# A two-layer graph network on one core: transfers transpose five of eight key blocks, the adjacency is cast in DRAM, queries lie in tile order

## The chip, the cores and the metric

The kernel runs on 1 core of one Trainium2 chip. The metric is the device time of one execution in microseconds (us). Time of the kernel before: median 2885.42 us of 3 runs.

## The reference

`x` is 4096 x 256, `adj` is 4096 x 4096 of zeros and ones, both float32. Layer 1 is masked attention with 8 heads of key size 64, layer 2 a mean over neighbours; each is followed by a residual and a layer norm.

```python
# layer 1, node_matrix = x
eye = jnp.eye(n); adj = jnp.maximum(adjacency_matrix, eye)
q = jnp.einsum('nd,hdk->hnk', node_matrix, Wqs)      # k, v likewise
scores = jnp.einsum('hqk,hmk->hqm', q, k) * kd ** (-0.5)
scores = scores + 0.01 * eye - 1e16 * (1.0 - adj)
att = jax.nn.softmax(scores, axis=-1)
y = jnp.einsum('hqm,hmk,hko->qo', att, v, Wo)
x = layernorm(x + y)
# layer 2, h = x
deg = jnp.sum(adj, axis=1, keepdims=True) + 1e-05
out = ((adj / deg) @ h) @ W_neigh.T + b_neigh + h @ W_self.T + b_self
x = layernorm(x + relu(out))
```

## The kernel before

Everything is written out by hand: each engine has its own stream of instructions, ordered by semaphores, and all DMAs are issued on SP's queue. Float32 factors are split into a high and a low float16 part ("planes"). A tile is 128 rows of queries (T = 32 tiles), a chunk 1024 keys (NC = 4), a block of keys is 512 (NS = 8).

**Prologue.** `x` is transposed by PE (L527), then q and k of all heads are projected in pairs of heads (L542), split by ACT (`stage`, high) and DVE (low), and moved by SP from the two slots of `stage`: q to the DRAM tensor `q_planes` (L280), k to `kstack` (L301). ACT waits on `pair_out` before it writes a slot of `stage` again. Then v is projected (L551) and written over the place of `stage`.

**Layer 1.** 32 tiles of 8 heads; a "slot" is one head's turn in each engine's stream. `g` is the head of the slot, `g1`, `g2` the next two. In a slot:
- PE: `turn` transposes blocks 0 to 3 (chunks 0 and 1) of the probabilities of head g through PSUM, 4 transposes of 128 x 128 each (L587); `scores` makes the four chunks of head g2, 4 matmuls of 512 columns each (L567); `values` and `cross_values` add 64 matmuls (L598 from `probT`, L607 from `crossT`). Head 0 also turns the last tile's output (`turn_att`, L616), head 1 projects it (`project`, L624).
- DVE: `add_mask` (L982) adds the mask to a chunk of scores and takes its maximum; `low` (L994) makes the low plane of a transposed block; `max_of_row`, `sum_row`, `invert_sum`, `keep_head` are small.
- ACT: `exps` (L791) four times, `high` (L803) the high plane of a block from PSUM, `plane_high` (L798) that of chunk 2, `take_low` (L809).
- POOL: `plane_high` (L476) of chunk 3 and two `plane_low` (L482) of chunks 3 and 2; in heads 4 to 6 also the mask of the next tile (`mask_diagonal`, `write_mask`, L462).
- SP: four transposing transfers SBUF to SBUF (L321, L325), 128 x 1024 float16 each, give `crossT`, the transposed planes of chunks 2 and 3. Besides, once per tile: four mask pieces of 512 KB (L267), the diagonal (L270), the tile's store and the next x (L329, L334), and the next tile's queries in eight transfers of 64 KB (L288), 256-byte rows.

The score PSUM has two chunks, so `scores(c)` waits for `add_mask(c - 2)`; `prob` holds two heads, so `add_mask` of head g2 waits until the chunk of head g has been transposed. `EXP_COUNT` says in which order the chunks of exponentials come.

**Layer 2.** A linear phase (L702) makes `gsplit`, the neighbour term's factor as planes, and `self_term`. Then, for each of 32 tiles, 128 rows of the adjacency (2 MB, L415) are loaded, turned to float16 by ACT with their sum as degree (L893), transposed by PE (L723, 32 transposes), moved out of PSUM by ACT (L900) and DVE (L1125), and PE aggregates (L734, 32 matmuls of 512 columns: high and low plane side by side).

## Time and profile before

| | |
|---|---|
| median of 3 runs | 2885.42 us (2883.81 to 2886.1) |
| the profiled execution | 2883.65 us |
| its span in the profile | 2881.9 us |
| granted TensorE clock, mean | 0.999 of full |
| busy, share of the span | PE 99%, weight loads 73%, DVE 78%, ACT 79%, POOL 54% |
| DMA, 16 engines | 73.3% busy, 161 GB/s mean |

Busy is the time in which an engine had an instruction under way. The DMA share is the mean busy share of the core's 16 DMA engines, counted by the time their packets took. The profile names lines as L567; the DMA-issuing queue of SyncE is called SPq.

### The profile page before, as it was taken

What the parts mean: (1) busy time and instruction counts of PE and PEld (TensorE: products, weight loads), DVE (VectorE), ACT (ScalarE), POOL (GpSimd) and SP (SyncE); (2) the same over time, 40 slices, a digit from 0 to 9 for tenths busy, and PEclk for the clock granted to TensorE, in tenths of its full rate; (3) what the DMA queues carried; (4) which work ended last, traced back from release to release, by engine and by line L of the source; (5) the groups of instructions that cost most, each with busy time, mean ns of one, the idle gap of its engine ahead of it and who ended that gap; (6) DMA issues with size and microseconds to landing.
All of it is one profiled execution on the core that took longest, in us unless ns stands there. A gap on an engine that the chain in (4) does not pass through costs nothing.

```text
span 2881.9 us, 82413 instructions
## 1 busy us (share of the span) xinstructions
PE 2846.1 (99%) x27656; PEld 2092.6 (73%) x27656; DVE 2260.5 (78%) x4807; ACT 2285.3 (79%) x3970; POOL 1561.1 (54%) x1094
## 2 busy tenths in 40 slices
PE   8999999999999999999999999999999999999999
PEld 4447777777777777777777777777777777745555
DVE  2358888888888888888888888888888888845555
ACT  3258888888888888888888888888888888846564
POOL 0016666666666666666666666666666666500000
PEclk9999999999999999999999999999999999999999
DMA  6628877777777777777777777777777777755674
GB/s 199 153 51 152 153 157 156 158 154 157 156 156 157 157 156 155 157 156 157 155 157 155 156 156 157 156 156 155 155 156 156 157 156 158 125 188 201 263 258 153
DMA packets 1210881, 462.95 MB, mean 161 GB/s; under 512 B 1162448, under 2 KB 1188304, under 8 KB 1204688
## 3 DMA queue, kind: packets, MB, share of 16 engines
q1 hardware_dynamic: 1210832, 462.33, 73.3%
q8 instruction: 27, 0.44, 0.1%
q14 instruction: 22, 0.18, 0.0%
HBM read 168.56 MB, written 16.78 MB: 64 GB/s over the span
## 4 chain that ended last, share of the span: by engine, by line
PE 93%; SPq 2%; DMA 2%; ACT 1%; POOL 1%; issue 1%; DVE 0%; POOLq 0%; DVEq 0%; ACTq 0%
PE banks L567 29%; PE banks L598 15%; PE banks L607 15%; PE banks L587 14%; PE banks L734 8%; PE banks L542 4%; PE banks L723 2%; PE banks L702 2%; PE banks L624 2%; PE banks L551 1%; SPq L325 1%; DMA flank<-in_adj_dram 1%; SPq L321 1%; POOL prob L482 1%; PE banks L616 0%
## 5 line engine op out<-in xcount | busy, mean ns | idle before, releaser
L982 DVE CUSTOM_DVE_ANT_0 prob<-banks,addmask 128x1024 f32<-128x1024 f32 x1024 | 1245.1, 1218 | 277.7 <-PE banks L567 171.4
L791 ACT ACTIVATE prob<-prob,neg_max 128x1024 f32<-128x1024 f32 x1024 | 1168.5, 1153 | 12.0 <-DVE neg_max L989 12.0
L482 POOL TENSOR_TENSOR prob<-prob,flank 128x1024 f16<-128x1024 f32 x512 | 1095.9, 2140 | 127.1 <-ACT flank L798 89.8
L994 DVE TENSOR_TENSOR probT<-banks,probT 128x512 f16<-128x512 f32 x1024 | 675.5, 681 | 31.5 <-ACT probT L803 31.4
L476 POOL CAST flank<-prob 128x1024 f16<-128x1024 f32 x256 | 265.4, 1037 | 750.6 <-ACT prob L791 747.2
L567 PE MATMUL banks<-kstack,q_hi 128*128 128x512 f16 x2048 | 609.3, 379 | 4.7 <-DVE chunk_max L982 2.7
L567 PE MATMUL banks<-kstack,q_lo 128*128 128x512 f16 x2048 | 609.2, 379 | 0.0
L598 PEld LDWEIGHTS banks<-vstack,probT 128*128 128x128 f16 x8192 | 509.7, 98 | 126.0 <-issue 10.8
L598 PE MATMUL banks<-vstack,probT 128*128 128x128 f16 x8192 | 582.7, 219 | 2.3 <-DVE probT L994 1.9
L803 ACT ACTIVATE probT<-banks 128x512 f16<-128x512 f32 x1024 | 555.2, 597 | 33.4 <-PE banks L587 1.0
L607 PE MATMUL banks<-vstack,crossT 128*128 128x128 f16 x8192 | 541.0, 219 | 4.5 <-DMA crossT<-prob 4.4
L607 PEld LDWEIGHTS banks<-vstack,crossT 128*128 128x128 f16 x8192 | 500.0, 98 | 58.6 <-DMA crossT<-prob 6.1
L587 PE MATMUL banks<-ident,prob 128*128 128x128 f32 x4096 | 533.9, 273 | 1.5 <-ACT prob L791 1.5
L587 PEld LDWEIGHTS banks<-ident,prob 128*128 128x128 f32 x4096 | 438.6, 140 | 1.9 <-ACT prob L791 1.7
L567 PEld LDWEIGHTS banks<-kstack,q_lo 128*128 128x128 f16 x2048 | 200.4, 98 | 241.6
L798 ACT ACTIVATE flank<-prob 128x1024 f16<-128x1024 f32 x256 | 271.6, 1061 | 2.0 <-DMA crossT<-prob 1.9
L809 ACT ACTIVATE row_low<-banks,inv_sum 128x64 f32<-128x64 f32 x256 | 80.4, 314 | 243.0 <-PE banks L598 243.0
L734 PE MATMUL banks<-vstack 128*128 128x512 f16 x1024 | 241.2, 379 | 0.0
L567 PEld LDWEIGHTS banks<-kstack,q_hi 128*128 128x128 f16 x2048 | 177.5, 98 | 74.3 <-DVE chunk_max L982 12.4
L791 ACT ACTIVATION_READ_ACCUMULATOR prob<-prob,neg_max 128x1 f32 x1024 | 208.9, 204 | 0.0
L734 PEld LDWEIGHTS banks<-vstack 128*128 128x128 f16 x1024 | 95.0, 98 | 91.6
L462 POOL TENSOR_SCALAR addmask<-flank 128x1024 f32<-128x1024 f32 x128 | 133.0, 1046 | 33.7 <-DMA flank<-in_adj_dram 23.5
(83 smaller groups left out, 1618.1 us busy)
## 6 DMA issues: line engine op xcount, KB each, us to landing
flank<-in_adj_dram SPq DMA_DIRECT2D x128, 512.0 KB, 4.3
addmask<-in_adj_dram SPq DMA_DIRECT2D x16, 2048.0 KB, 7.7
flank<-in_adj_dram SPq DMA_DIRECT2D x16, 2048.0 KB, 9.3
q_planes<-vstack SPq DMA_DIRECT2D x8, 1024.0 KB, 5.8
q_hi<-q_planes SPq DMA_DIRECT2D x128, 64.0 KB, 2.4
q_lo<-q_planes SPq DMA_DIRECT2D x128, 64.0 KB, 2.3
kstack<-vstack SPq DMA_DIRECT2D x16, 512.0 KB, 8.1
crossT<-flank SPq DMA_TRANSPOSE x512, 3.3
```

What stands on the lines that cost most here:

```text
L476: pool.tensor_copy(high_plane[:, 1, :], prob[:, h % 2, 3 * CHUNK:N]).then_inc(plane_high_ready[1], 1)
L482: pool.tensor_tensor(low_plane(h, i), prob[:, h % 2, first:first + CHUNK], high_plane[:, i, :], ALU.subtract).then_inc(plane_low_ready[i], 1)
L567: mm = pe.matmul(score_ps[c % 2][:, b, :], q[:, h, :], kstack[:, h, c * CHUNK + b * SUB:c * CHUNK + (b + 1) * SUB], start=(part == 0), sto ...
L587: mm = pe.transpose(bank_of(s)[:, b * P:(b + 1) * P], prob[:, h % 2, m * P:(m + 1) * P], ident[:, :])
L598: mm = pe.matmul(av_ps, probT[:, s % NPT, b, part, :], vstack[:, h, s * BS + b, :], start=(s == 0 and b == 0 and part == 0), stop=(s == 2 ...
L607: mm = pe.matmul(av_ps, crossT[:, i, part, b, :], vstack[:, h, CROSS[i] * CB + b, :], start=False, stop=False)
L734: mm = pe.matmul(banks[:, 4 + i, :], adjT[i][:, m * P:(m + 1) * P], gsplit[:, m].rearrange("p s d -> p (s d)"), start=(m == 0), stop=(m == ...
L791: act.activation(cols, cols, ACT.Exp, bias=neg_max[:, h % 2:h % 2 + 1], accum_out=chunk_sum[:, h % 2, c:c + 1]).then_inc(exp_ready, 1)
L798: act.activation(high_plane[:, 0, :], prob[:, h % 2, 2 * CHUNK:3 * CHUNK], ACT.Copy).then_inc(plane_high_ready[0], 1)
L803: act.activation(probT[:, s % NPT, :, 0, :], bank_of(s).rearrange("p (b q) -> p b q", b=BS), ACT.Copy).then_inc(hi_ready, 1)
L982: dve.tensor_tensor_reduce(prob[:, h % 2, cols], score_ps[c % 2].rearrange("p b n -> p (b n)"), addmask[:, cols], 1.0, LOWEST, ALU.add, AL ...
L994: dve.tensor_tensor(probT[:, s % NPT, :, 1, :], bank_of(s).rearrange("p (b q) -> p b q", b=BS), probT[:, s % NPT, :, 0, :], ALU.subtract). ...
```

## The change

**Layer 1.** PE transposes 3 of the 8 key blocks (`TURNED`: blocks 0, 2, 3) instead of 4, each with a PSUM bank and a slot of `probT` of its own. Block 1 (`HALF`) is split in place: ACT writes its high plane (`plane_half`), POOL its low plane (`half_low`), both into the last 512 words of chunk 3 in `prob`, and a fifth transposing transfer per head (`cross_half`) gives `halfT`, which `half_values` uses at the end of the slot. The orders of the slot change: ACT makes all four exponentials of head g1 in slot g, PE and DVE follow; there is one head's skew less. The masks are written in the order of `MASK_COUNT`.

**Queries.** They are stored in DRAM as `q_tiles`, in the order in which a tile needs them: 16 transfers for each quarter of the queries, in pieces of 256 bytes, then a copy inside DRAM doubles them (`q_doubled`). SP waits for that copy before it goes on. A tile's queries come in two transfers with 2 KB per partition. PE's transposes of `x` and the projections of q are interleaved by quarters of `x`.

**Adjacency.** POOL issues six transfers per tile (`cast_adj`, heads 0 to 4 and 7) that cast 128 rows of `adj` into the DRAM tensor `adj16`, float16; before each it waits for the one before (`cast_next`).

**Layer 2.** Transposing transfers bring `adj16` into four buffers `adjT` straight from DRAM; PE has no transposes. The degree comes from two columns of ones in `gsplit` (258 columns high, 256 low, two matmuls per block). The float16 conversion and the copies out of PSUM are gone.

```diff
-    NPE = NS // 2
+    TURNED = (0, 2, 3)
+    NPE = len(TURNED)
     CROSS = (2, 3)
+    HALF = 1
-    EXP_COUNT = {3: 1, 0: 2, 2: 3, 1: 4}
+    EXP_COUNT = {3: 1, 2: 2, 0: 3, 1: 4}
+    MASK_COUNT = {0: 1, 2: 2, 1: 3, 3: 4}
+    CAST_HEADS = (0, 1, 2, 3, 4, 7)
+    CAST_ROWS = (0, 24, 48, 72, 96, 112, P)
...
-                for s in range(2):
-                    sp.dma_start(q_planes[s, j * P:(j + 1) * P, :], stage[:, j % 2, s, :]
-                                 ).then_inc(pair_out[j % 2], 16)
+                tiles = slice(j * T // 4, (j + 1) * T // 4)
+                for h in range(H):
+                    for s in range(2):
+                        sp.dma_start(q_tiles[tiles, h // HH, 0:KD, s, h % HH, :].rearrange("t k n -> k t n"),
+                                     stage[(h % 2) * KD:(h % 2 + 1) * KD, j % 2, s,
+                                           (h // 2) * CHUNK:(h // 2 + 1) * CHUNK].rearrange(
+                                               "k (t n) -> k t n", n=P)).then_inc(pair_out[j % 2], 16)
...
             for i in range(2):
                 sp.wait_ge(pair_out[i], OUT_COUNT[2])
+            for part in range(2):
+                sp.dma_start(q_tiles[:, part, KD:2 * KD].rearrange("t k s h n -> t (k s h n)"),
+                             q_tiles[:, part, 0:KD].rearrange("t k s h n -> t (k s h n)")).then_inc(q_doubled, 16)
+            sp.wait_ge(q_doubled, 32)
...
+            def cross_half(g, h):
+                wait_apart(sp, half_low_ready, g + 1)
+                if later(g, 1):
+                    wait_apart(sp, av_done, g * NAV)
+                sp.dma_start_transpose(halfT[:, :, :, :].rearrange("p s b q -> p (s b) q"),
+                                       half_planes(h).rearrange("p s n -> p (s n)")).then_inc(half_crossed, 16)
...
+            for i in range(NT):
+                sp.dma_start_transpose(adjT[i], adj16_rows[i]).then_inc(adjT_loaded[i], 16)
+            def next_adj(quad, i):
+                sp.wait_ge(agg_done, NT * quad + i + 1)
+                sp.dma_start_transpose(adjT[i], adj16_rows[NT * quad + i + NT]).then_inc(adjT_loaded[i], 16)
...
+            def cast_adj(t, k):
+                rows = slice(CAST_ROWS[k], CAST_ROWS[k + 1])
+                pool.dma_start(adj16_rows[t][rows, :], adj_rows[t][rows, :], max_dma_last_dim=8192
+                               ).then_inc(adj_cast, 16)
+            def cast_next(t, k):
+                wait_apart(pool, adj_cast, 16 * (t * NCAST + k + 1))
+                if k + 1 < NCAST:
+                    cast_adj(t, k + 1)
+                elif not isinstance(t, int) or t + 1 < T:
+                    cast_adj(t + 1, 0)
...
+            def half_low(g, h):
+                wait_apart(pool, half_high_ready, g + 1)
+                planes = half_planes(h)
+                pool.tensor_tensor(planes[:, 1, :], prob[:, h % 2, HALF * SUB:(HALF + 1) * SUB], planes[:, 0, :],
+                                   ALU.subtract).then_inc(half_low_ready, 1)
...
+            def aggregate(t, i):
+                hi, lo = banks[:, 4 + 2 * (i % 2), 0:DW], banks[:, 5 + 2 * (i % 2), 0:D]
+                for m in range(T):
+                    pe.matmul(hi, adjT[i][:, m, :], gsplit[:, m, 0:DW], start=(m == 0), stop=(m == T - 1))
+                    mm = pe.matmul(lo, adjT[i][:, m, :], g_lo[:, m, :], start=(m == 0), stop=(m == T - 1))
+                mm.then_inc(agg_done, 1)
...
+            def plane_half(g, h):
+                act.wait_ge(exp_ready, g * NC + EXP_COUNT[0])
+                act.wait_ge(plane_low_ready[1], g + 1)
+                act.activation(half_planes(h)[:, 0, :], prob[:, h % 2, HALF * SUB:(HALF + 1) * SUB], ACT.Copy
+                               ).then_inc(half_high_ready, 1)
...
+                if c == 0 and later(g, 2):
+                    wait_apart(dve, half_low_ready, g - 1)
+                if c == 3 and later(g, 2):
+                    wait_apart(dve, half_crossed, 16 * (g - 1))
```

## Rows read from the trace of the kernel before

**Rows 1.** The page's first part: busy time, share and instructions of each engine.
```profile
PE 2846.1 (99%) x27656; PEld 2092.6 (73%) x27656; DVE 2260.5 (78%) x4807; ACT 2285.3 (79%) x3970; POOL 1561.1 (54%) x1094
```

**Rows 2.** The page's chain that ended last, shares by engine.
```profile
PE 93%; SPq 2%; DMA 2%; ACT 1%; POOL 1%; issue 1%; DVE 0%; POOLq 0%; DVEq 0%; ACTq 0%
```

**Rows 3.** Stretches: slots of heads 0, 3, 4 of a tile, sum of eight.
```profile
core 0: us, PE busy (x) PEld busy (x) DVE busy (x) ACT busy (x) POOL busy (x), PEclk, DMA share, GB/s
1000.83:1010.05 9.22, 9.22 (x103) 7.34 (x101) 7.71 (x17) 8.20 (x14) 4.47 (x4) 1.00 1.01 196
...
1029.35:1038.14 8.79, 8.79 (x100) 6.88 (x97) 7.99 (x18) 7.82 (x14) 5.33 (x4) 1.00 0.65 127
1038.14:1046.92 8.78, 8.78 (x99) 6.87 (x97) 7.92 (x17) 7.82 (x14) 7.26 (x9) 1.00 0.67 134
...
sum 72.44, PE 72.44 PEld 56.98 DVE 62.72 ACT 63.19 POOL 48.73; mean PE 9.05 PEld 7.12 DVE 7.84 ACT 7.90 POOL 6.09
```

**Rows 4.** DMA queue and issues in the tile 1000.83:1073.27.
```profile
q1 hardware_dynamic: 36722, 11.28, 77.4%
...
crossT<-prob SPq DMA_TRANSPOSE x17, 3.1
crossT<-flank SPq DMA_TRANSPOSE x16, 3.2
```

**Rows 5.** Timeline of PE, head 3: start us, us, line, operation.
```profile
1029.35 1.48 PE L587 MATMUL banks<-ident,prob 128*128 128x128 f32 x12
1030.67 0.59 PE L567 MATMUL banks<-kstack,q_hi 128*128 128x512 f16 x2
1031.10 0.59 PE L567 MATMUL banks<-kstack,q_lo 128*128 128x512 f16 x2
```

**Rows 6.** Groups by line: busy us, mean ns of one, idle before.
```profile
L482 POOL TENSOR_TENSOR prob<-prob,flank 128x1024 f16<-128x1024 f32 x512 | 1095.9, 2140 | 127.1 <-ACT flank L798 89.8 <-POOL flank L476 1.4
L994 DVE TENSOR_TENSOR probT<-banks,probT 128x512 f16<-128x512 f32 x1024 | 675.5, 681 | 31.5 <-ACT probT L803 31.4
...
L803 ACT ACTIVATE probT<-banks 128x512 f16<-128x512 f32 x1024 | 555.2, 597 | 33.4 <-PE banks L587 1.0
...
L798 ACT ACTIVATE flank<-prob 128x1024 f16<-128x1024 f32 x256 | 271.6, 1061 | 2.0 <-DMA crossT<-prob 1.9
```

**Rows 7.** The line L321, a transposing transfer: issue in ns, landing in us.
```profile
L321 SPq DMA_TRANSPOSE crossT<-flank x512: 1230/1238/2442, 199.2 to 2516.3; - x171
...
DMA to landing us min/median/max: 3.0/3.3/5.4
```

**Rows 8.** Stretches of large loads (2534 to 2544 us) and of kstack's copies.
```profile
138.00:140.00 2.00, 2.00 (x6) 0.91 (x5) 0.00 (x0) 0.00 (x0) 0.00 (x0) 1.00 0.99 234
...
2534.00:2538.00 4.00, 3.95 (x7) 1.92 (x8) 0.09 (x1) 0.72 (x3) 0.00 (x0) 0.57 1.14 414
2538.00:2544.00 6.00, 5.96 (x19) 2.74 (x18) 3.14 (x9) 3.03 (x9) 0.00 (x0) 1.00 1.02 433
```

**Rows 9.** Layer 2: timeline of PE, and the stretch 2610 to 2860 us.
```profile
2613.00 1.89 PE L734 MATMUL banks<-vstack 128*128 128x512 f16 x8
2614.73 0.61 PE L723 MATMUL banks<-prob,vstack 128*128 128x128 f16 x8
2615.17 1.89 PE L734 MATMUL banks<-vstack 128*128 128x512 f16 x8
...
2610.00:2860.00 250.00, 250.00 (x1842) 141.43 (x1841) 135.75 (x345) 151.59 (x143) 0.00 (x0) 1.00 0.66 244
```

**Rows 10.** Prologue: timeline, chain, and line L288 (issue ns min/median/max).
```profile
9.69 1.97 PE L527 MATMUL banks<-ident,vstack 128*128 128x128 f32 x8 [1.12 <-DMA vstack<-in_x_dram]
...
16.58 1.10 SPq L260 DMA_DIRECT2D wreg<-in_L_gnn_Wks_dram  x1
...
22.84 110.15 PE banks L542 x256
...
147.57 41.48 PE banks L551 x96
...
L288 SPq DMA_DIRECT2D q_hi<-q_planes x128: 598/620/1404, 87.6 to 2448.6; - x128
```

More of the change, by code:

```diff
@@ L251, in _, with load_x @@
         def _(sp):
-            for i in range(4):
+            def load_x(i):
                 sp.dma_start(x_all[:, i * T // 4:(i + 1) * T // 4, :],
@@ L258, in _ @@
                              ).then_inc(wq_loaded, 16)
+            for i in range(1, 4):
+                load_x(i)
             for c in range(DC):
@@ L531, in _ @@
[L531 to L547 removed]
+            QT = T // 4
@@ new lines, in project_x, with queries @@
+            def project_x(w, n, j, m):
+                for c in range(DC):
+                    mm = pe.matmul(banks[:, n, :], w[:, c, 2 * j:2 * j + 2, :].rearrange("p h k -> p (h k)"),
+                                   xT_all[:, c, m * SUB:(m + 1) * SUB], start=(c == 0), stop=(c == DC - 1))
+                mm.then_inc(kv_filled, 1)
+            def queries(i):
+                pe.wait_ge(xT_emptied, 4 * i + 4)
+                for k in range(8):
+                    n = 8 * i + k
+                    if n >= 4:
+                        pe.wait_ge(kv_lo, n - 3)
+                    project_x(wq, 4 + n % 4, k // 2, 2 * i + k % 2)
@@ L548, in _ @@
+            turn_x(0)
+            turn_x(1)
+            pe.wait_ge(wq_loaded, 16 * DC)
+            for i in range(4):
+                queries(i)
+                if i < 2:
+                    turn_x(i + 2)
+            pe.wait_ge(wkv_loaded, 16 * 2 * DC)
+            n = PAIRS * NS
+            for j in range(PAIRS):
+                for m in range(NS):
+                    pe.wait_ge(kv_lo, n - 7)
+                    project_x(wk, n % 8, j, m)
+                    n += 1
             for t in range(T):
@@ L601, in values, with half_values @@
+            def half_values(g, h):
+                pe.wait_ge(half_crossed, 16 * (g + 1))
+                for b in range(BS):
+                    for part in range(2):
+                        mm = pe.matmul(av_ps, halfT[:, part, b, :], vstack[:, h, HALF * BS + b, :],
+                                       start=False, stop=(b == BS - 1 and part == 1))
                 mm.then_inc(av_done, 1)
@@ L740, in _ @@
-            pe.wait_ge(hT_ready, T)
-            pe.wait_ge(ident16_ready, 1)
-            for k in range(4):
-                turn_adj(0, 0, k)
-            pe.wait_ge(g_lo_ready, T)
-            def pair(t2, first=False, last=False):
-                for i in range(2):
-                    t = 2 * t2 + i
-                    for k in range(4):
-                        if not (last and i == 1):
-                            turn_adj(t + 1, 1 - i, k)
-                        if k == 0 and not first:
-                            pe.wait_ge(neigh_ready, t - 1)
-                        aggregate(t, i, k)
@@ L756, in _ @@
-            pair(0, first=True)
-            with pe.Fori(1, T // 2 - 1) as t2:
-                pair(t2)
-            pair(T // 2 - 1, last=True)
+            def aggregate(t, i):
[4 more added lines that the diff above has]
+                mm.then_inc(agg_done, 1)
@@ new lines, in _, with quad_of @@
+            pe.wait_ge(g_lo_ready, T)
+            pe.wait_ge(ones_ready, 1)
+            def quad_of(quad, first=False):
+                for i in range(NT):
+                    t = NT * quad + i
+                    pe.wait_ge(adjT_loaded[i], 16 * (quad + 1))
+                    if not (first and i < 2):
+                        pe.wait_ge(neigh_ready, t - 1)
+                    aggregate(t, i)
+            quad_of(0, first=True)
+            with pe.Fori(1, T // NT) as quad:
+                quad_of(quad)
@@ new lines, in high_planes @@
+            def high_planes(p):
+                for k in range(NS):
+                    n = p * NS + k
+                    act.wait_ge(kv_filled, n + 1)
+                    if k == 0 and p >= 2:
+                        act.wait_ge(pair_out[p % 2], OUT_COUNT[p // 2])
+                    act.activation(stage[:, p % 2, 0, k * SUB:(k + 1) * SUB],
+                                   banks[:, 4 + n % 4 if p < PAIRS else n % 8, :], ACT.Copy,
+                                   scale=SCALE if p < PAIRS else 1.0).then_inc(kv_hi, 1)
@@ L819, in slot @@
                 g1, h1, _ = head(t, h, 1)
-                if live(g):
-                    exps(g, h, 2)
-                if live(gb):
-                    high(gb, 3)
-                if h == 1 and later(t, 1):
-                    take_turned(t - 1)
-                if live(g):
-                    plane_high(g, h)
-                    exps(g, h, 1)
                 if live(gb):
```

457 lines of the change are left out of this document (181 added, 276 removed).

## The prediction

> **What bounds the kernel now.** I read the page's first two parts, then the chain, then stretches. TensorE (PE) is busy 99% of the span [rows 1], and 93% of the chain that ended last is PE work [rows 2]. Cutting the span into stages gives three: a prologue to 190 us (projections), attention from 190 to 2527 us, layer 2 from 2594 us on. In attention the stretches of single heads show PE busy for all of a slot: 8.79 us for a plain head, at a granted clock of 1.00, and 72.44 us for a tile of eight (heads 0 and 1 carry the tile's output projection) [rows 3]. DVE has 62.7 and ACT 63.2 busy in 72.44, POOL 48.7 [rows 3]. So PE sets the pace, and what takes matmuls off it is worth its full time until the next engine, or the transfers, stop keeping up. Those are the thing to watch: the 16 DMA engines are busy 77% of a tile [rows 4], more than POOL and nearly as much as the others.
>
> **Attention: what goes.** Of 16 float32 block transposes per head 12 stay. The PE timeline has 12 of them from 1029.35 to the next group at 1030.67, 1.32 us [rows 5]: 0.11 each. Four fewer for each of 256 heads: 256 x 0.44 = 112.6 us. The value matmuls stay 64 a head, the score matmuls 16. A plain slot becomes 8.35 us, a tile 72.44 - 3.52 = 68.92 us, if PE stays the bound.
>
> **Attention: what the other engines get.** ACT loses one eviction of 512 columns (0.60 us) and gains the high half plane, also 512 columns; a copy of 1024 takes 1.06 [rows 6], so 0.5 to 0.6: no change, 7.8 of 8.35 us a slot. DVE loses one subtraction (0.68 [rows 6]): 8.0 becomes 7.3. POOL gains half_low: half of a 2.14 us subtraction [rows 6], 1.07 us. In the head with the diagonal it has 7.26 us now [rows 3], so 8.3, and with the issue of a cast it is over 8.35 there; other heads give that back. What POOL delivers late is the low half plane; DVE's mask add of chunk 0 two heads on waits for it (new), behind it on DVE queue low(g, 1) and the next adds, and PE's third score group waits for those. Laid out on the slot, half_low ends about 1.1 us into the next slot, and PE would notice from about 3. The new waits of SP (half_low_ready, av_done of the whole head) hold only transfers of the next head, which are not due yet.
>
> ACT's order is new: all four exponentials of the next head lie inside this slot. From the first high plane (0.6 us into the slot, after one group of four transposes) it has 3 evictions, 4 exponentials, two copies, some 7.4 us, then take_low, which can't start before PE's last matmul. That leaves some 0.4 us in a slot; head 0, with the 0.6 us take_turned against 0.44 us on PE, runs over by a little. I put the losses from this tightness at 0 to 1.5 us a tile, and take 0.8: 25 us in all.
>
> **Attention: the transfers.** A tile now takes 77.4% of 72.44 = 56.1 us of all 16 engines [rows 4]. A plain head (4 transposing transfers and a 64 KB load) has 0.65 x 8.79 = 5.7 us [rows 3], so 1.39 us each; SP spends 1.24 us issuing one [rows 7]. The tile's window has 33 of them [rows 4]: 45.9 us, and 10.2 for the rest. After: 40 x 1.39 = 55.6. The rest loses about 1 us, since the queries come as 2 KB rows in 2 transfers instead of 256-byte rows in 8. The cast reads 2.1 MB a tile, as much as the four mask loads; from 433 GB/s (5 us [rows 8]) to the rate of these loads between transposes (under 2 us per 512 KB: 7 us), plus 1.05 MB written (2 to 3 us). Sum: 55.6 + 9.2 + 5 to 10 = 70 to 75 us against a PE tile of 68.9. That would be over the limit if a share of 1.00 were one. But the share counts time that packets are under way, and stretches at 1.02 to 1.14 are there with twice the bytes [rows 8]; bytes asked for are about 15.5 MB in 69 us, 225 GB/s (cast counted by its reads), against 196 in head 0's slot [rows 3], where PE lost nothing. A transposing transfer lands 3.0 to 3.3 us after its issue begins [rows 7]; in the new order it has about 2.5 us to spare before PE needs it. I take it that the engines carry this, barely, with the 25 us above covering it.
>
> The trace shows nothing of transfers issued by POOL. The Trainium skill's page "DMA: Bandwidth & Descriptors" (Issuing engines are not separate DMA queues) says that they run on the same 16 engines and interleave with SP's: by that rule the cast adds to the 56 us rather than running beside them. No run here shows it yet.
>
> Attention: -112.6 + 25 = **-88 us** (-113 to +66, see the second rival).
>
> **Layer 2.** A group of 8 transposes and 8 aggregations takes 2615.17 - 2613.00 = 2.17 us, of which the transposes 0.44 [rows 9]; 32 tiles, of four groups each, 8.68 us a tile. After: 64 matmuls of 258 and 256 columns. A 512-column one goes through in 0.216 (two in 0.43 [rows 5]), so 0.109: 7.0 us a tile. 32 x (8.68 - 7.0) = 54 us saved, if adjT comes in time. A tile is 1 MB of transposed transfer: 4 x 1.24 = 5.0 us of issue, 4 x 1.39 = 5.6 us of engines, and the 0.4 us store: under 7.0. These read SBUF, the new ones DRAM; the 256-byte pieces of wk come from DRAM at 1.10 us of issue per 1024 [rows 10], no slower. DVE and ACT have 136 and 152 us busy in 250 [rows 9] and lose their copies. The casts are all done long before. **-54 us** (-57 to +60).
>
> **Prologue.** This gets longer. First, the start: x's second quarter is there at 9.7 us [rows 10]; with wq between, queries begin at about 14.5 instead of 22.8 [rows 10], with 4 us of transposes still to do: quarters of queries are ready at 28, 44, 60, 74 instead of 38 and on to 78. Each is then stored by 16 transfers of 512 pieces of 256 bytes. Issue: 0.60 us at 256 pieces and 1.10 at 1024 [rows 10], so some 0.8: 13 us a quarter (bounds 9.6 and 22, the latter if a written piece costs twice a transposed one). Last store landed at 90 (to 118). Then 8.4 MB are copied inside DRAM, and SP waits for that, with load_q and all kstack copies queued behind: 19 us at 433 GB/s, twice that if reads and writes add up [rows 8]; I take 26. So SP goes on at 116 (109 to 157). Stage has two slots: the key pairs 2 and 3 (14 us each) wait for the copies of pairs 0 and 1 (four of 512 KB at 234 GB/s, 9 us a pair [rows 8]), and V waits for the last copy: 116 + 12 + 14 + 14 + 11 = 167, against 147.6 now [rows 10]. That is +20; with stores at 22 us a quarter +47; at the far ends +13 and +88. A PE that stood idle also starts slow: a granted clock of 0.57, so the lower level of 1.2 GHz for most of the time, in the 4 us after 7 half-idle ones [rows 8]: 2 us. I take **+33 us**.
>
> On the stores the Trainium skill, "DMA: Bandwidth & Descriptors" (Specifications), asks for 512 bytes or more and says that below this the engine reads, modifies and writes. No row of the trace writes such pieces to DRAM; by that rule the +47 is the better figure, and the whole 14 us later.
>
> **The sum.** The profiled execution took 2883.65 us for a span of 2881.9, so 1.75 lie around it; the median of the runs, 2885.42, is 1.8 above. 2883.65 - 88 - 54 + 33 = 2774.7: forecast **2775 us**.
>
> **Rivals.**
> 1. All is hidden: a tile at 68.9 and a prologue at +15: 2883.65 - 112.6 - 54 + 15 = 2732. For it: PE lost nothing at a share of 1.01. Against: ACT's 0.4 us. Chance 0.13.
> 2. The transfers become the bound, and it is slower. If the engines can't pass a share of 1.00 over a whole tile, the tile takes what its transfers take, 74.5 us: 32 x (74.5 - 72.44) = +66 in place of -88: 2929. Place: PE before cross_values and half_values, DVE before its adds. It decides from a tile of 73.1 us, where 21 us lost in attention eat what layer 2 and the prologue leave. For it: the sum of 70 to 75, and the unknown cost of the casts. Against: stretches over 1.00. Chance 0.20. (The page's rule on issuing engines, above, speaks for this rival.)
> 3. The prologue at its far end, stores and doubling slow: +88: 2830. Chance 0.14.
> 4. Transposing out of DRAM is slow, 10.5 us a tile in layer 2 instead of 7.0: +58 in place of -54: 2887. Chance 0.08.
> 5. The forecast, 2745 to 2805: 0.45.
>
> **How the numbers follow.** Rival 4 in milder and harder forms gives 0.01 to faster, 0.03 to no change and 0.04 to slower. So faster, with the forecast and rivals 1 and 3, has 0.73; within 0.2% (6 us, about what a measurement can tell from no change) 0.03; slower, with rival 2, 0.24. The range of 8 in 10 leaves out the top of rival 2: 2725 to 2905.
>
> **What would show it.** In the changed profile: transposes of keys x3072 at 0.11 us, a plain slot of 8.35 us with PE full; if PE waits on transposed transfers and the DMA share of a tile is at 1.0, rival 2. ACT with almost no idle and high planes as PE's releaser: ACT's tightness. V's first matmul at 167, and SP idle until the doubling lands. Layer 2 at 7.0 us a tile; PE waiting on adjT there: rival 4. I would be wrong mostly by the price of the cast, which no row shows.

## The result, and the profile after

The changed kernel takes 3250.09 us (median of 4 runs, 3247.6 to 3254.12) against 2885.59 for the kernel before: a ratio of 1.1266 with an interval of [1.1249, 1.1282]. The forecast was 2775, in a range of 2725 to 2905. The profiled execution has a span of 3250.6 us.

The page of the changed kernel, its busy times, queues and chain:
```profile
PE 2846.0 (88%) x26632; PEld 2081.6 (64%) x26632; DVE 2071.4 (64%) x4453; ACT 2141.8 (66%) x3862; POOL 1947.1 (60%) x1542
...
q1 hardware_dynamic: 1581040, 504.30, 85.0%
q0 software_dynamic: 11264, 33.57, 8.3%
q8 instruction: 288, 4.72, 0.6%
...
PE 35%; SPq 18%; issue 17%; DMA 15%; POOL 10%; ACT 4%; POOLq 1%; DVE 0%; ACTq 0%; DVEq 0%
```
PE was 99% busy and 93% of the chain [rows 1, 2]. Now it has 1024 matmuls fewer, the same busy time, and only 35% of the chain. Two things stand out: transfers and SP's issues hold a third of the chain, and "issue" holds 17%, time in which an engine waits for nothing that the profile shows. Queue q8, which brings instructions, moved 288 packets; in the kernel before it was this:
```profile
q8 instruction: 27, 0.44, 0.1%
```
The waits of the changed kernel (engine, line, releaser: us in total, times, longest) say where PE stands:
```profile
PE banks L699 <- DMA crossT<-prob: 150.8, 123, 3.9
...
PE banks L671 <- issue: 97.5, 29, 4.1
PE banks L653 <- issue: 95.9, 29, 4.6
```
The loop over tiles runs 30 times (tiles 1 to 30), so it jumps back 29 times, and both waits for "issue" come 29 times. The timeline of PE around one jump:
```profile
1501.96 0.61 PE L691 MATMUL banks<-vstack,halfT 128*128 128x128 f16 x8
...
1505.54 1.09 PE L671 MATMUL banks<-ident,prob 128*128 128x128 f32 x8 [2.97 <-issue]
...
1510.43 3.60 PE L653 MATMUL banks<-kstack,q_sb 128*128 128x512 f16 x8 [3.80 <-issue]
```
PE stops for 2.97 us, does eight transposes, stops for 3.80 us, and then needs 3.60 us for eight score matmuls, which take 1.72 at full clock (two in 0.43 [rows 5]). The profile shows nothing that either group was waiting for. The granted clock of those microseconds, after the two idle stretches:
```profile
1510.40:1514.00 3.60, 3.57 (x9) 1.45 (x10) 1.32 (x4) 0.00 (x0) 1.11 (x1) 0.50 0.82 259
```
That is 0.50, the lower of the clock's two levels, 1.2 GHz.

**A ledger.** The line that transposes a tile's attention output runs once a tile, so its first and last start cut every span into three: up to the first, 31 tiles, and the end. The line in the kernel before, then in the changed one:
```profile
L616 PE MATMUL banks<-ident,wreg x128: 272/273/327, 279.3 to 2525.8; 128*128 128x128 f32 x128
```
```profile
L708 PE MATMUL banks<-ident,wreg x128: 272/273/330, 305.0 to 2941.2; 128*128 128x128 f32 x128
```
A tile takes (2525.8 - 279.3) / 31 = 72.47 us before and 85.04 after. The same cut for every kernel of this study (us; start is the prologue, tile 0 and most of the head behind it, end is the last tile's projection and layer 2):
```
kernel             start   tile   end    span    time (median or one run)
before             279.3   72.47  356.1  2881.9  2885.59
after              305.0   85.04  309.4  3250.6  3250.09
e1_after_fill30    306.5   76.14  308.6  2975.5  2976.23
e2_before_fill90   277.0   77.52  360.5  3040.6  3045.72
e2_before_fill55   278.7   72.35  358.9  2880.5  2882.18
g1_layer2_only     284.5   74.10  308.0  2889.6  2893.52
c1_early_casts     286.9   74.38  310.4  2903.2  2905.06
h1_layer1_only     300.7   70.35  361.7  2843.2  2840.74
h1_fill0           294.2   80.23  361.8  3143.0  3155.87
x1_thin_casts      301.6   72.08  309.8  2845.9  2847.43
x2_thin_masks      304.8   75.71  309.4  2961.2  2962.77
h2_q_planes        279.7   73.55  361.9  2921.5  2923.44
b1_loads_later     294.4   70.15  359.7  2828.8  2833.98
b2_doubling_last   280.6   70.39  360.5  2823.3  2823.87
```
From before to after: +25.7 at the start, 31 x 12.57 = +389.7 in the tiles, -46.7 at the end, together +368.7, which is the difference of the spans. Layer 2 and the prologue are near what was forecast; the tiles are the question.

### The profile page after: what moved, and what is told of

The parts are those of the page before. It is cut to its first block, busy times and chain, and to the rows that moved or that the text cites. A ratio compares the mean times of both kernels' runs of the same rounds, so it can differ in the third digit from the quotient of the medians.

```text
span 3250.6 us, 84532 instructions
## 1 busy us (share of the span) xinstructions
PE 2846.0 (88%) x26632; PEld 2081.6 (64%) x26632; DVE 2071.4 (64%) x4453; ACT 2141.8 (66%) x3862; POOL 1947.1 (60%) x1542
## 4 chain that ended last, share of the span: by engine, by line
PE 35%; SPq 18%; issue 17%; DMA 15%; POOL 10%; ACT 4%; POOLq 1%; DVE 0%; ACTq 0%; DVEq 0%
DMA crossT<-prob 12%; PE banks L653 9%; SPq L354 7%; SPq L350 6%; POOL prob L543 5%; PE banks L699 5%; PE banks L671 4%; PE banks L798 4%; PE banks L799 3%; PE banks L682 3%; ACT prob L857 3%; SPq L360 2%; PE banks L608 2%; POOL flank L537 2%; PE banks L790 2%
## 5 line engine op out<-in xcount | busy, mean ns | idle before, releaser
L653 PE MATMUL banks<-kstack,q_sb 128*128 128x512 f16 x4096 | 1075.3, 398 | 100.8 <-issue 95.9
L653 PEld LDWEIGHTS banks<-kstack,q_sb 128*128 128x128 f16 x4096 | 392.2, 101 | 459.8 <-issue 165.0
L876 ACT ACTIVATE probT<-banks 128x512 f16<-128x512 f32 x768 | 450.7, 587 | 262.9 <-PE banks L671 252.1
L1033 DVE TENSOR_TENSOR probT<-banks,probT 128x512 f16<-128x512 f32 x768 | 523.8, 682 | 130.4 <-ACT probT L876 112.9
L671 PE MATMUL banks<-ident,prob 128*128 128x128 f32 x3072 | 460.1, 283 | 107.2 <-issue 97.5
L682 PEld LDWEIGHTS banks<-vstack,probT 128*128 128x128 f16 x6144 | 414.6, 99 | 131.5 <-issue 9.9
L682 PE MATMUL banks<-vstack,probT 128*128 128x128 f16 x6144 | 475.2, 221 | 1.6 <-DVE probT L1033 1.6
L549 POOL TENSOR_TENSOR prob<-prob 128x512 f16<-128x512 f32 x256 | 296.6, 1158 | 146.4 <-ACT prob L871 146.3
L871 ACT ACTIVATE prob<-prob 128x512 f16<-128x512 f32 x256 | 158.3, 618 | 12.4 <-POOL prob L543 11.9
L691 PE MATMUL banks<-vstack,halfT 128*128 128x128 f16 x2048 | 158.7, 221 | 3.1 <-DMA halfT<-prob 2.8
L691 PEld LDWEIGHTS banks<-vstack,halfT 128*128 128x128 f16 x2048 | 126.5, 99 | 6.8 <-DMA halfT<-prob 6.3
```

The source lines that it names most:

```text
L549: pool.tensor_tensor(planes[:, 1, :], prob[:, h % 2, HALF * SUB:(HALF + 1) * SUB], planes[:, 0, :], ALU.subtract).then_inc(half_low_ready, 1)
L653: mm = pe.matmul(score_ps[c % 2][:, b, :], q_sb[:, h // HH, part, h % HH, :], kstack[:, h, c * CHUNK + b * SUB:c * CHUNK + (b + 1) * SUB], ...
L671: mm = pe.transpose(bank_of(k)[:, b * P:(b + 1) * P], prob[:, h % 2, m * P:(m + 1) * P], ident[:, :])
L682: mm = pe.matmul(av_ps, probT[:, k, b, part, :], vstack[:, h, TURNED[k] * BS + b, :], start=(k == 0 and b == 0 and part == 0), stop=False)
L691: mm = pe.matmul(av_ps, halfT[:, part, b, :], vstack[:, h, HALF * BS + b, :], start=False, stop=(b == BS - 1 and part == 1))
L876: act.activation(probT[:, k, :, 0, :], bank_of(k).rearrange("p (b q) -> p b q", b=BS), ACT.Copy).then_inc(hi_ready, 1)
```

## Experiments

**1. Is TensorE's program fetched again at every jump?** PE's part of the compiled kernel is a list of 64-byte instructions; the places below are counted in that list, not read from a profile. The tile loop of the kernel before is 1633 of them from number 2521 on, that of the changed kernel 1606 from number 2493 on: shorter, but shifted. The test moves the changed loop to a later place by idle transposes ahead of everything (two instructions each, less one in all) and leaves the loop as it is.
```diff
             pe.wait_ge(const_ready, 1)
+            for _ in range(30):
+                pe.transpose(banks[:, 7, 0:P], ident[:, :], ident[:, :])
```
In the changed kernel, 30 of them (loop from number 2552):

> The changed kernel with 30 more transposes of the identity into an unused bank at PE's very start, where it waits for x anyway (60 instructions, a load and a matmul each). Nothing else moves but the place of PE's tile loop in its instruction stream. The compiled loop has 1606 instructions; its first one goes from number 2493 to 2552, in blocks of 256 from 0.74 of block 9 to the end of block 9. Theory F (refetch): in the changed kernel the loop touches one block too many to stay resident, so that each jump back fetches it anew: 9.6 us of each tile (two waits of PE without a releaser, 3.2 and 3.8 us, and matmuls at the lower clock after them). With the loop moved it touches one block fewer once the program's preamble is counted, the 288 instruction packets fall to about 30, and 29 x 9.6 = 280 us go: 2970 us. Rival D (the transfers are the bound, at a share of 1.0, and the waits only take up time that PE would lose to them later): the waits go and the time stays within 3230 to 3260 us, or falls by less than 80 us. Rival I (the waits come from something else at the start of a tile): 3250 us and 288 packets.

Measured: 2976.23 us, ratio to before 1.0303 [1.0285, 1.032]. Thirty extra operations make the changed kernel 274 us faster, near the 2970 of the refetch theory. The rival that expected the time to stay, because the transfers would fill the gap, is out. From its page, and the line that is the tile's clock:
```profile
q8 instruction: 28, 0.46, 0.1%
```
```profile
L710 PE MATMUL banks<-ident,wreg x128: 272/273/327, 306.5 to 2666.9; 128*128 128x128 f32 x128
```
The waits for "issue" at the jump are gone, and the 260 packets too: 9 for each of 29 jumps, of 4.26 MB / 260 = 16 KB, so 256 instructions each. A tile takes 76.14 us, 8.90 less. That is a mean over 31 tiles; over the 29 jumps it is 31 x 8.90 / 29 = 9.5 us for each, of which PE stands still for (97.5 + 95.9) / 29 = 6.7.

The same in the kernel before, with 90 (loop from 2700) and 55 (loop from 2630; the expectation says 2631):

> The kernel before with 90 such transposes at PE's start: its loop of 1633 instructions moves from number 2521 to 2700. Theory F: it now touches one block too many, instruction packets rise from 27 to about 288, and each of 29 jumps costs two fetches. The transfers are less loaded here, so 2 to 4 us each and some time at the lower clock: 5 to 9 us a tile, 2885 + 145 to 260 = 3030 to 3145 us, of which up to 5 us are the added transposes. Rival I: 2885 to 2892 us.

> The kernel before with 55 such transposes: the loop starts at number 2631 and still touches the smaller number of blocks. Theory F: no refetch, 27 instruction packets, 2883 to 2890 us. If it is the added instructions themselves that cost, half of what the 90 cost.

Measured: 3045.72 us with 90, ratio 1.0546 [1.0524, 1.0567]; 2882.18 us (one run) with 55. The page and a wait of the one with 90:
```profile
q8 instruction: 289, 4.73, 0.7%
```
```profile
PE banks L600 <- issue: 86.6, 29, 3.5
```
With 55 the packets are 27. So the kernel before, changed in nothing but its loop's place, loses 160 us, and moved less far it loses nothing: it is the place and no part of the change. Places 2521, 2552 and 2630 keep the loop, 2493 and 2700 don't. One reading fits all five: blocks of 256 instructions, some 39 to 66 instructions that the runtime puts ahead of the kernel's own, and a loop that stays while it touches at most 7 blocks and is fetched anew where it touches 8. The count ahead is inferred from these five places, not read off, and the reading leaves one thing open: a loop in 8 blocks fetches 9 packets a jump, one more than it touches. Every other kernel below has its loop at 2521 (g1, c1) or 2552 and moves 27 or 28 packets, but for h1_fill0 in experiment 4.

The Trainium skill, "Runtime: NRT & Kernel Launch" (Instruction fetch mechanics), says that TensorE has room for 2048 instructions, filled in blocks of 256 (16 KB), and that a taken branch whose target is not in the current window of 2 pages makes a fetch. The traces agree on the 16 KB, and on a fetch at the jump for the loops at 2493 and 2700. They differ on the window: the loops at 2521, 2552 and 2630 jump back by more than 1600 instructions, over six blocks, and fetch nothing at 29 jumps (27 or 28 packets in the whole span).

**2. The parts alone.** g1 is the kernel before with the casts and the new layer 2, its attention unchanged:
```diff
+            def cast_adj(t, k):
+                rows = slice(CAST_ROWS[k], CAST_ROWS[k + 1])
+                pool.dma_start(adj16_rows[t][rows, :], adj_rows[t][rows, :], max_dma_last_dim=8192
+                               ).then_inc(adj_cast, 16)
...
-                sp.dma_start(adj32[i], adj_rows[2 * t2 + i + 2]).then_inc(adj1_loaded[i], 16)
+                sp.dma_start_transpose(adjT[i], adj16_rows[NT * quad + i + NT]).then_inc(adjT_loaded[i], 16)
```

> The kernel before with the adjacency part of the change alone: POOL's casts into DRAM during attention and layer 2 without transposes; queries and the transposing transfers of layer 1 as before (4 a head, no halfT), and PE's loop at the same place. Layer 2 showed 52 us less in the changed kernel. Theory T (it is the fifth transposing transfer that overfills the DMA engines): the casts fit beside four, attention stays at 2337 us or gains up to 20 us, total 2835 to 2855 us. Rival C (the casts are what the engines can't carry): attention grows by 60 us and more, total 2890 to 3000 us.

Measured: 2893.52 us, ratio 1.0018 [1.0009, 1.0028]. The end is 48 us shorter, as foreseen, and the casts take it back: 1.63 us a tile, 51 us over 31. Its queues and PE's largest wait, in the stretch 1000 to 1500 us and over the span:
```profile
q1 hardware_dynamic: 249052, 76.85, 75.6%
q0 software_dynamic: 2384, 7.15, 11.4%
```
```profile
PE banks L637 <- DMA crossT<-prob: 37.7, 34, 3.1
```
The engines are 87% busy, not full, and PE waits 37.7 us for transposed blocks where the kernel before waits 4.4. These waits are not spread out. 31 of the 34, 34.3 us in all, fall at one place, once a tile, late in the slot of head 7. Around one of them (start us, us):
```profile
1164.57 0.56 POOL L487 DMA_DIRECT2D adj<-in_adj_dram  x1
1164.69 1.23 SPq L330 DMA_TRANSPOSE crossT<-prob  x1
...
1169.51 1.07 PE L637 MATMUL banks<-vstack,crossT 128*128 128x128 f16 x16 [1.02 <-DMA crossT<-prob]
```
POOL issues the cast of head 7, SP issues a transposing transfer 0.12 us later, and PE gets its blocks 4.8 us after that, where such a transfer lands in 3.4 us at the median. So 34.3 / 31 = 1.11 of the 1.63 us come from this one meeting; that another place for the cast would save them is not shown.

h1 is the other half: the changed attention and prologue, with the aligned loop of experiment 1, no casts, and the old layer 2:
```diff
-                if h in CAST_HEADS and later(t, 0):
-                    cast_next(t, CAST_HEADS.index(h))
...
-                sp.dma_start_transpose(adjT[i], adj16_rows[NT * quad + i + NT]).then_inc(adjT_loaded[i], 16)
+                    sp.dma_start(adj32[i], adj_rows[2 * t2 + i + 2]).then_inc(adj1_loaded[i], 16)
```

> The layer 1 part of the change alone, with PE's loop moved as in e1: five transposing transfers a head, query tiles and the new orders of the engines, but no casts; layer 2 as in the kernel before. A tile took 72.5 us before, 76.1 with all of the change and the loop moved. Theory O (the DMA engines are the bound, and casts of 8.9 us of their time a tile are what overfills them): without casts 67 to 70 us of transfers stand against 68.9 of PE, the tile falls to 69 to 71 us, total 2885 + 17 (prologue) - 45 to 110 = 2790 to 2857 us. Rival P (POOL and ACT are the bound by the new half planes and the new order): the tile stays at 75 to 76 us, total 2980 to 3010 us.

Measured: 2840.74 us, ratio 0.984 [0.9823, 0.9856]: faster than before. Its busy times in 1000 to 1500 us, its queue there, and over the span the largest waits of ACT and PE on transposed blocks:
```profile
1000.00:1500.00 500.00, 493.30 (x5324) 381.67 (x5322) 410.23 (x883) 451.30 (x804) 409.63 (x298) 1.00 0.97 190
```
```profile
q1 hardware_dynamic: 309406, 95.24, 96.6%
```
```profile
ACT flank L874 <- DMA crossT<-prob: 125.7, 116, 4.5
...
PE banks L677 <- DMA crossT<-prob: 37.5, 35, 3.4
```
PE is 99% busy again, and heads 2 to 5 take 8.35 or 8.36 us each, as forecast. But SP's own transfers already fill 96.6% of the engines: 0.966 x 70.35 = 68.0 us a tile. A tile's casts are 0.117 x 76.14 = 8.9 us in e1 (share below), and they cannot be added to that without the tile growing.

**3. Do the casts' bytes do it?** With e1 as the base, x1 leaves the casts as many as they are but copies two rows in each; the other rows of the copy of the adjacency are left out, and layer 2 transposes the first bytes of the adjacency itself in its place. x2 keeps the casts and makes POOL's masks 32 columns wide from tile 1 on instead of 1024, so the rest of each mask is left out: the rival, that POOL's work is what is late.
```diff
-                rows = slice(CAST_ROWS[k], CAST_ROWS[k + 1])
+                rows = slice(CAST_ROWS[k], CAST_ROWS[k] + 2)
```
```diff
-                mask = pool.tensor_scalar(addmask[:, cols], landing[:, c % 3, :],
+                few = CHUNK if isinstance(t, int) and t == 0 else 32
+                mask = pool.tensor_scalar(addmask[:, c * CHUNK:c * CHUNK + few], landing[:, c % 3, 0:few],
```

> e1 with casts of 2 rows instead of 16 or 24: as many DMAs, the same waits and issues of POOL, but a tenth of the bytes. Layer 2 transposes the raw bytes of the adjacency instead of the cast one, at the same size, so its sums are others; that is the part of the computation that is changed. Theory O: bytes are what costs, so the tile is that of h1, 69 to 71 us (total 2975 - 32 x 5 to 7 = 2750 to 2815 us). Rival W (POOL's wait for a cast and its 0.54 us issue delay the planes): 75 to 76 us a tile, total 2960 to 2980 us.

> e1 with masks of 32 columns instead of 1024 for all tiles but the first (the rest of the mask is left from tile 0; the loads are the same): takes 4 x 1.0 us a tile off POOL, in heads 5 and 6 where PE loses most. Theory O: the tile stays above 74.5 us. Rival M (POOL is late in the mask heads, and its planes start the transfers late): heads 5 and 6, 1.1 and 1.7 us over PE's own time, lose that, and the tile falls to 73 to 74 us; total 2880 to 2910 us.

Measured (one run each): x1 2847.43 us, x2 2962.77. The queues in 1000 to 1500 us, of e1 and then of x1:
```profile
q1 hardware_dynamic: 283633, 87.94, 89.0%
q0 software_dynamic: 2352, 7.01, 11.7%
```
```profile
q1 hardware_dynamic: 301227, 93.21, 95.1%
q0 software_dynamic: 1344, 0.69, 2.0%
```
In e1 the two shares add up to 1.007: the tile takes what its transfers take (0.890 x 76.14 = 67.8 us for SP's, 8.9 for the casts, 76.7 in all). With thin casts the tile falls by 4.06 us to 72.08, above the 69 to 71 that were foreseen and far from the rival's 75 to 76. POOL's masks are worth 0.43 us of a tile. So of the 5.79 us by which casts lengthen h1's tile 4.06 are bytes; 1.73 stay with 192 casts of two rows, and go to their issue on POOL and their small packets, which no run parts.

c1 tried to lighten the casts in the kernel with less traffic: g1 with ten tiles' casts in the prologue, and four casts of 88 rows in all in the later tiles.
```diff
-    CAST_HEADS = (0, 1, 2, 3, 4, 7)
-    CAST_ROWS = (0, 24, 48, 72, 96, 112, P)
+    CAST_HEADS = (2, 3, 4, 7)
+    CAST_ROWS = (0, 24, 48, 64, 88)
```

> g1 (the adjacency part alone, 2893 us: casts cost 1.6 us a tile, 51 us, and layer 2 gives 52 back) with 10 of the 32 tiles cast by POOL during the prologue, where the engines are less than half busy, and four casts of 88 rows a tile instead of six of 128 rows, in heads 2, 3, 4 and 7, which load no mask. Theory O: the cost follows the share, with a threshold, so it falls to 0.3 to 0.8 us a tile; the prologue may lose up to 10 us to the copies of kstack: 2840 to 2875 us. Rival W (it is POOL's wait and issue that cost): 1.1 us a tile, 2865 to 2885 us.

Measured: 2905.06 us, ratio 1.0062 [1.0045, 1.0079], a miss for both theories: a third fewer bytes, and a tile of 74.38 instead of 74.10. Its casts' share was 7.7% against 11.4%. In the kernel with four transposing transfers a head it is thus not the total of bytes that costs. c1 keeps a cast in head 7, of 24 rows like g1's there, and its trace shows g1's wait at the same place:
```profile
1169.33 0.56 POOL L489 DMA_DIRECT2D adj<-in_adj_dram  x1
1169.47 1.23 SPq L331 DMA_TRANSPOSE crossT<-prob  x1
...
1174.29 1.07 PE L632 MATMUL banks<-vstack,crossT 128*128 128x128 f16 x16 [1.03 <-DMA crossT<-prob]
```
It comes 31 times again, 39.3 us in all where g1 has 34.3. So the trace points at which cast meets which transfer; no run moves that cast alone.

**4. The jump with full engines.** h1 with its 30 transposes taken out again, so that the loop stands at 2493, where the changed kernel has it:

> h1_layer1_only without the 30 extra transposes in front, so that TensorE's loop stands where it stands in the changed kernel; no casts in it. Refetch theory (where the loop's 1606 instructions lie decides whether they are fetched again at every jump, and the fetch waits behind the transfers): about 290 instruction packets instead of some 30, TensorE waiting for "issue" once a tile, and a tile longer by between 5.05 us (the early shift of the kernel before, transfer share 78%) and 8.90 us (the changed kernel, engines full): 70.35 + 5.05 to 8.90 = 75.4 to 79.3 us, so 2841 + 31 x 5.05 to 8.90 = 2997 to 3117 us, likeliest near 3060 as the transfers stand at 97%. Rival (the stall at the jump needs the casts, which hold the queues): within 10 us of h1's 2840.7.

Measured: 3155.87 us, ratio 1.0939 [1.0921, 1.0958]; the tile is 80.23, 9.88 longer than h1's and above the upper bound of 8.90. Waits and instruction packets:
```profile
PE banks L647 <- issue: 87.0, 29, 3.8
PE banks L675 <- DMA crossT<-prob: 82.1, 53, 3.2
PE banks L629 <- issue: 56.6, 29, 2.4
```
```profile
q8 instruction: 287, 4.70, 0.6%
```
The casts have no part in it. The fetch itself costs (87.0 + 56.6) / 29 = 4.95 us a jump; the matmuls behind it at the lower clock, and 82.1 us of waits for transposed blocks where h1 had 37.5, are part of the rest, which I have not divided further. The place costs 5.05 us a tile where the transfers fill 78% of the engines (e2), 8.90 and 9.88 where they fill 97% and more. For each of the 29 jumps that is 5.4, 9.5 and 10.6 us, and the stop of PE alone is 86.6 / 29 = 2.99 in e2, 6.7 in the changed kernel and 4.95 here.

**5. The order of the queries, alone.** h2 is h1 with the queries kept and loaded as before.
```diff
-                sp.dma_start(q_sb[:, part].rearrange("p s h n -> p (s h n)"),
-                             q_tiles[t, part].rearrange("k s h n -> k (s h n)")).then_inc(q_loaded[part], 16)
+                for s, q in enumerate((q_hi, q_lo)):
+                    for half in range(2):
+                        sp.dma_start(q[half * KD:(half + 1) * KD, part * HH:(part + 1) * HH, :],
...
```

> h1_layer1_only with the queries kept and loaded as in the kernel before (two planes of rows, eight loads of 64 KB a tile, no doubling); nothing left out. Theory A (the tile order of the queries gives nothing in the loop and costs the prologue): q1's share times the tile is 56.7 us in the kernel before and 68.0 us in h1, 11.3 us apart, while eight more transposing transfers alone account for 8 x 1.24 to 1.39 = 9.9 to 11.1 us, so the order of the queries saves nothing; the prologue's 17 us come back: 2824 us, 2815 to 2832. Rival B (the loads in 256-byte pieces and SP's six more issues of 0.65 us a tile cost where the engines are 97% busy): a tile longer by 1 to 2 us, 2855 to 2886 us.

Measured: 2923.44 us, ratio 1.0128 [1.0111, 1.0145], slower than h1 by 83 us, though its start is 21 us shorter. Both theories undersized it: the tile is 3.20 us longer. The engines are no reason, 0.924 x 73.55 = 68.0 us, the same as in h1. The chain in 1000 to 1500 us, and the line that issues the loads (issue in ns); then the same line in h1:
```profile
by line: SPq L353 18.4%; SPq L349 16.2%; issue 14.2%; SPq L359 7.2%; SPq L316 6.4%; DMA crossT<-prob 6.4%; POOL prob L520 5.6%; PE banks L630 4.0%; ACT prob L866 4.0%; PE banks L676 2.6%; POOL flank L514 1.7%; PE banks L659 1.6%; SPq L294 1
...
L316 SPq DMA_DIRECT2D q_hi<-q_planes x128: 598/616/747, 82.4 to 2495.2; - x128
```
```profile
L314 SPq DMA_DIRECT2D q_sb<-q_tiles x64: 332/337/530, 117.0 to 2416.6; - x64
```
SP issues 8 x 0.61 = 4.9 us of loads a tile instead of 2 x 0.34 = 0.7, on the queue that carries 40 transposing transfers at 1.24 = 49.6 us, and 48% of the chain is now SP's issue. The loss sits in heads 5 and 1, 1.8 and 0.9 us longer than in h1, where PE waits for transposed blocks. In h1 the order of the queries is needed, then: it pays 3.2 us a tile. The run changes the number of loads and the size of their pieces together, so that it is the issue that costs rests on the chain and on the equal engine time; and with the casts in, it was not tried.

**6. The prologue.** In h1 SP waits for the doubling of the queries in DRAM ahead of the copies of the keys. b1 moves the wait and the two loads behind those copies, b2 the doubling too. The cut is from b2, against the kernel before:
```diff
+            for j in range(PAIRS):
+                for s, ready in enumerate((kv_hi, kv_lo)):
+                    sp.wait_ge(ready, (PAIRS + j + 1) * NS)
+                    for e in range(2):
+                        sp.dma_start(kstack[s * KD:(s + 1) * KD, 2 * j + e, :],
+                                     stage[e * KD:(e + 1) * KD, j % 2, s, :]).then_inc(pair_out[j % 2], 16)
             for i in range(2):
                 sp.wait_ge(pair_out[i], OUT_COUNT[2])
             for part in range(2):
...
```

> h1_layer1_only with the wait for the doubled queries and the first two loads of queries moved behind the copies of the keys on SP. Theory (SP's queue stands 27.7 us behind the doubling in DRAM, and the key copies that free the staging buffer stand behind it): keys no longer wait for it, V starts some 15 to 28 us earlier than 165, and the time is 2813 to 2826 us. Rival (the doubling holds the 16 engines, so the key copies behind it land no earlier): under 5 us gained, 2836 to 2841 us.

> b1_loads_later with the doubling of the queries in DRAM itself issued behind the copies of the keys, not only the wait for it. Theory (the engines work through the doubling before the key copies that are issued behind it: in b1 the first key copies took 34.9 us to land where later ones took 8.7): the key copies land in 9 us, V starts at 142 to 148 us, as in h2, the doubling's 28 us lie beside V's 41.5 us, scores start near 186, and the time is 2834 minus 12 to 16: 2818 to 2822 us. Rival (the scores now wait for the doubled queries, since doubling and load end after V): V starts near 145, but PE waits before its first score, and the time stays at 2828 to 2836.

Measured: b1 2833.98 us, ratio 0.9821 [0.9804, 0.9837]; b2 2823.87 us, ratio 0.9777 [0.9761, 0.9793], the fastest of all. The chain from 85 us on, of h1, b1 and b2:
```profile
89.32 27.70 DMA q_tiles<-q_tiles
...
162.08 41.48 PE banks L615 x96
```
```profile
91.79 34.91 DMA kstack<-vstack
...
157.80 41.48 PE banks L616 x96
```
```profile
132.91 8.56 DMA kstack<-vstack
142.91 41.48 PE banks L615 x96
185.79 1.91 PE banks L631 x8
```
In b1 the wait on SP is gone, but the copies land 34.9 us after their issue: the engines do the doubling first. So the rival was mostly right: V starts 4.3 us earlier and not 15 to 28, and the time is 6.8 us better. In b2 V starts at 142.91 instead of 162.08 and the scores at 185.79, with no wait for the doubled queries. The time is 17 us better than h1's by the medians, 20 by the profiled executions, and the start 20. Both runs lie just outside what their theories gave (2813 to 2826 and 2818 to 2822).

## Why the prediction was wrong, point by point

**Direction and size.** The forecast missed by 475 us. By the runs: the refetch at the jump 274 (after against e1); tiles of 76.14 instead of the forecast's 69.7, 32 x 6.4 = 205; the prologue 16 less than taken. 2775 + 274 + 205 - 16 = 3238, 12 short of the result; 7 of these are layer 2, which gave 47 instead of 54. The tiles alone turn the direction: e1, without the refetch, is still 3% slower than before.

**What bounds the kernel: right, and one thing not looked at.** PE set the pace, and the transfers were named as what would stop keeping up. The step that is missing from the sum is the fetch of PE's instructions at the loop's jump, put at nothing without a reason: it measured 274 us. No step asked where PE's instructions come from. The queue that brings them stood on the page of before, with 27 packets over the whole span and nothing to attract attention, and the ledger of PE's instructions would have shown a loop of 1633 near the size that stays. No rival covered it, and it is the larger half of the miss.

**Attention, what goes: right.** h1 has heads of 8.34 to 8.36 us against 8.35 forecast. The 25 us for tightness: h1's tile is 70.35 against 68.92 for pure PE, 1.4 us a tile or 46 us, above the 0.8 taken and inside the 0 to 1.5. Most of it sits in head 6 (9.54 us against 8.35), where PE waits 1.0 us a tile for transposed blocks, not for ACT as argued; head 7 has 8.59. Head 1 with 10.16 is near its own work, 68.92 - 8.78 - 6 x 8.35 = 10.04. POOL's work is hardly late, by x2: 0.43 us of a tile in all.

**The transfers: the step that failed.** "I take it that the engines carry this, barely" is where the forecast went wrong in what the change does. The sum before it was nearly right: 64.8 us forecast for SP's own transfers and 68.0 measured in h1, 5 to 10 for the casts and 8.9 measured. The sum of 70 to 75 is really 76.7, and the argument that set it aside, that stretches at 1.02 to 1.14 existed [rows 8], confused a peak over a few microseconds with a rate for a tile. Over 500 us no kernel here shows more than 1.01. Nor was the rate reached that the forecast asked for: its 15.5 MB a tile in 69 us are 225 GB/s, in e1's 76.14 us they are 204. Of e1 (the 190 GB/s count a cast by what it writes):
```profile
1000.00:1500.00 500.00, 467.39 (x4874) 352.50 (x4873) 382.90 (x809) 409.52 (x736) 392.93 (x309) 0.99 1.01 190
```
Rival 2 is what happened to e1: 76.14 us a tile against its 74.5, 2976 against its 2929. It had a chance of 0.20 with an arithmetic that already pointed to it, which should have made it the forecast. The rule of the Trainium skill, "DMA: Bandwidth & Descriptors" (Issuing engines are not separate DMA queues), is borne out: q0's 11.7% come on top of q1's 89.0%.

**The queries: costed at nothing in the loop.** "The rest loses about 1 us" counted engine time. What the order of the queries brings is, by h2, issue time on SP, 4.2 us a tile, worth 3.2 us where SP carries 40 transposing transfers. SP was named as busy with 1.24 us an issue [rows 7], and its sum over a tile was never made.

**Layer 2: right.** -54 forecast; after's end is 46.7 us shorter, g1's 48.1. A tile of 1 MB is issued in 4.67 us and lands in 6.7, and PE is not held. PE's stretch of the changed kernel, and the issuing line:
```profile
3050.00:3200.00 150.00, 150.00 (x1349) 131.21 (x1347) 58.79 (x189) 16.12 (x42) 0.00 (x0) 1.00 0.76 166
```
```profile
L449 SPq DMA_TRANSPOSE addmask<-adj x14: 4523/4669/4986, 3022.8 to 3201.3; - x14
...
DMA to landing us min/median/max: 6.6/6.7/7.9
```
The working, four issues of 1.24 and four of 1.39 us of engines, gave 5.0 and 5.6. Rival 4 (10.5 us a tile) did not come.

**Prologue: the mechanism right, the size too large.** V was forecast at 167 and starts at 165.01; the doubling was taken at 26 us and took 27.95. From the changed kernel's chain:
```profile
92.31 27.95 DMA q_tiles<-q_tiles
...
165.01 41.48 PE banks L637 x96
207.90 1.92 PE banks L653 x8
```
The scores start 17.4 us later than before; +33 stood 13 above V's +20, to allow for slow stores and a slow clock. Those were not slow: 64 stores in 56.5 us, 0.88 each, 0.65 of it issue. On the Trainium skill's "DMA: Bandwidth & Descriptors" (Specifications), that pieces under 512 bytes are read, modified and written: the +47 that hung on it did not come. But the pieces are not free. The queue over the stores, 33 to 89 us of the changed kernel:
```profile
q1 hardware_dynamic: 32204, 8.00, 66.8%
```
0.668 x 56 us for 8.00 MB is 214 GB/s for full engines, half of the 433 of large loads [rows 8]. It did not show in the time because SP's issue was slower. Whether a read ahead of each write is the reason no run here tells.

## What to carry to other kernels

Before shortening a loop on TensorE, look at the packets of the instruction queue and at where the loop lies among blocks of 256 instructions; a few idle operations ahead of it were worth 8% of the time here, and a faster loop (h1) lost all its gain, and 9% more, by standing at 2493 instead of 2552. Where a change moves work from an engine to the transfers, make two sums over a whole period, the engines' share and the issuing queue's time, and believe them when they pass the period; short stretches above 1.00 prove nothing. A long copy that nobody needs at once should be issued behind the short ones that somebody waits for, since waiting later for it is not enough.

## What the runs showed of the hardware that was not expected

- A loop of 1606 to 1633 instructions on PE stays or is fetched whole at each jump, by its place alone: 27 or 28 packets against 287 to 289. The tile is then longer by 5.05 us with the engines at 78% and by 8.90 to 9.88 with them at 97% and more; behind the stop eight matmuls run at the lower clock (3.60 us instead of 1.72).
- Transfers' shares over 500 us add up to at most 1.01; a cast from DRAM to DRAM of 2.1 MB read and 1.05 MB written takes 8.9 us of all 16 engines (e1).
- A cast of 24 rows issued 0.12 or 0.14 us ahead of a transposing transfer went with a wait of PE at the same place in each of 31 tiles, 1.1 us (g1) and 1.3 us (c1), with the engines at 87% and 84%.
- Stores of 256-byte pieces to DRAM took engine time at 214 GB/s, large loads at 414 to 433.
- Eight loads of 64 KB cost SP 4.9 us of issue and two of 256 KB 0.7, and with 40 transposing transfers beside them the tile is 3.2 us longer, at the same 68.0 us of the engines.
- Short copies issued behind a long one in the same queue landed after 34.9 us, against 8.6 us alone.
